# Replica loads issued in the order of their products, and masked rows laid out with the numbers of a sum side by side

### What is the reference?

```python
e = jnp.stack([tbl_0[ids[:, 0]], ..., tbl_38[ids[:, 38]]], axis=1)   # 512 x 39 x 16
Xi = X0 = e
for W, b in ((W0, b0), (W1, b1), (W2, b2)):                            # 128 outputs each
    Wr = W.reshape(H, F0_, Fi)
    Xi = jnp.einsum('hjk,bjd,bkd->bhd', Wr, X0, Xi) + b[None, :, None]
    res.append(Xi.sum(axis=2))
h = jnp.concatenate([jnp.concatenate(res, axis=1), dense_ctx], axis=1)
h = jnp.maximum(h @ W_top1 + b_top1, 0.0)
h = jnp.maximum(h @ W_top2 + b_top2, 0.0)
y = h @ W_top3
```

### Which lines change?

Within a step, `load_rep` is called in another order: load 0, then load 7 (the stack), then loads 1 to 6. In step 0 the same two loads are issued as before (6 and 7), now 7 first. The buffer `masked`, between `keep_row` and `sum_rows`, is laid out with the ten candidates `l` innermost instead of the 16 numbers `d`, so `keep_row` writes with a stride and `sum_rows` reads without one.

```diff
                 wait(sp, z_ready, (NT0 + 1) * (s - 1))
-                for t in range(0 if s > 0 else 1 + SPREAD, 2 + NT0):
-                    load_rep(s, t)
+
+                for t in (0, 1 + S, *range(1, 1 + NT0)):
+                    if s > 0 or t > SPREAD:
+                        load_rep(s, t)
...
                 nc.vector.tensor_tensor(
-                    masked[:, i % 3, 0:n * LOD].rearrange("p (f l d) -> p f l d", f=n, l=LO),
+                    masked[:, i % 3, 0:n * LOD].rearrange("p (f d l) -> p f l d", f=n, l=LO),
...
                 nc.vector.tensor_reduce(emb[:, every(SMALL_GROUPS[i])],
-                                        masked[:, i % 3, 0:n * LOD].rearrange("p (f l d) -> p f d l", f=n, l=LO),
+                                        masked[:, i % 3, 0:n * LOD].rearrange("p (f d l) -> p f d l", f=n, l=LO),
                                         AX.X, ALU.add).then_inc(small_made, 1)
```

### What did one profiled run look like?

The page is one execution under the profiler, slowest core; times in us unless marked ns, Lnnn a source line. Parts: engine busy times, 40 slices in busy tenths (PEclk is TensorE's granted clock), DMA queues, the critical chain, the costliest instruction groups (busy, mean ns, idle before and its releaser), DMA issues.

```text
span 718.6 us, 10597 instructions
## 1 busy us (share of the span) xinstructions
PE 679.0 (94%) x2757; PEld 498.2 (69%) x2757; DVE 589.5 (82%) x2025; ACT 369.9 (51%) x1088; POOL 424.4 (59%) x396
## 2 busy tenths in 40 slices
PE   3897899999799999997999999999799999999998
PEld 2855576777577777776677776777577777768583
DVE  7666899999799999987895599999699999999400
ACT  2445365675446474756263164766446464646303
POOL 6458578647778787558687178545345454546400
PEclk8899899999999999999899999999999999999999
DMA  8623231002332220012231020002322212000000
GB/s 171 263 55 82 74 91 50 2 1 72 91 79 77 62 58 4 1 43 80 77 84 47 16 79 18 1 5 74 86 78 75 59 48 78 0 1 2 0 1 0
DMA packets 31274, 39.27 MB, mean 55 GB/s; under 512 B 11256, under 2 KB 16525, under 8 KB 30958
## 3 DMA queue, kind: packets, MB, share of 16 engines
q1 hardware_dynamic: 25280, 36.66, 17.2%
q0 software_dynamic: 4352, 1.12, 1.9%
q10 hardware_dynamic: 1582, 0.82, 0.8%
HBM read 10.09 MB, written 0.00 MB: 14 GB/s over the span
## 4 chain that ended last, share of the span: by engine, by line
PE 63%; DVE 14%; SPq 13%; DMA 4%; issue 3%; ACT 1%; DVEq 0%
PE y_ps L475 14%; PE y_ps L477 13%; PE y_ps L476 13%; SPq L350 12%; PE acc L457 11%; DVE prod L777 10%; PE z_ps L491 5%; PE g_ps L484 3%; DMA g_sum<-in_L_rec_W 2%; PE y_ps L599 2%; DVE z_ring L734 1%; DMA rep<-x_sb 1%; DVE x_tail L751 1%; DVE z L755 1%; SPq L332 1%
## 5 line engine op out<-in xcount | busy, mean ns | idle before, releaser
L777 DVE SCALAR_TENSOR_TENSOR prod<-y_ps,x_p,prod 128x128 f32<-128x128 f32 x1600 | 434.9, 340 | 41.4 <-PE y_ps L477 38.7
L928 ACT ACTIVATE prod<-y_ps,x_p 128x128 f32<-128x128 f32 x768 | 219.0, 368 | 265.1 <-PE y_ps L477 263.1
L475 PE MATMUL y_ps<-w_head,x_head 128*128 128x512 f32 (+1 forms) x640 | 304.3, 476 | 4.4 <-DVE prod L777 4.3
L386 POOL TENSOR_TENSOR prod<-prod 128x896 f32<-128x896 f32 x64 | 140.8, 2200 | 188.4 <-DVE prod L777 187.7
L476 PE MATMUL y_ps<-w_tail,x_head 128*128 128x512 f32 (+1 forms) x640 | 251.3, 393 | 0.0
L477 PE MATMUL y_ps<-w_head,x_tail 128*128 128x512 f32 (+1 forms) x640 | 250.4, 391 | 0.0
L376 POOL DMA_INDIRECT emb<-in_tbl,idx x136 | 137.6, 1011 | 50.7 <-issue 30.2
L475 PEld LDWEIGHTS y_ps<-w_head,x_head 128*128 128x128 f32 x640 | 121.8, 190 | 60.1 <-DVE prod L777 20.2
L476 PEld LDWEIGHTS y_ps<-w_tail,x_head 128*128 128x128 f32 x640 | 121.6, 190 | 43.8 <-issue 21.2
L477 PEld LDWEIGHTS y_ps<-w_head,x_tail 128*128 128x128 f32 x640 | 121.2, 189 | 26.4
L457 PE MATMUL acc<-z_ring,w_tiles 128*128 128x512 f32 x192 | 103.2, 623 | 18.3 <-DVE z_ring L734 18.3
(11 more groups left out here) (99 smaller groups left out, 326.0 us busy)
## 6 DMA issues: line engine op xcount, KB each, us to landing
rep<-x_sb SPq DMA_DIRECT2D x273, 78.0 KB
g_sum<-in_L_rec_W SPq DMA_DIRECT2D x2, 2496.0 KB, 12.9
rep<-x_sb SPq DMA_DIRECT2D x46, 64.0 KB, 2.0
emb<-in_tbl,idx POOLq DMA_INDIRECT x136, 3.1
rep<-x_sb SPq DMA_DIRECT2D x90, 22.0 KB
rep<-x_sb SPq DMA_DIRECT2D x15, 58.0 KB
rep<-in_W_top SPq DMA_DIRECT2D x1, 768.0 KB, 4.7
z_ring<-in_L_rec_W SPq DMA_DIRECT2D x1, 760.5 KB, 5.7
```

The costliest lines, as they stand in the source:

```text
L386: nc.gpsimd.tensor_tensor(buf[:, 0:7], buf[:, 0:7], buf[:, 7:14], ALU.add).then_inc(pool_done, 1)
L475: pe.matmul(dst, head, wh, start=True, stop=False)
L777: nc.vector.scalar_tensor_tensor(lane, src, x0_scalar(t, j), lane, ALU.mult, ALU.add).then_inc(dve_done, 1)
L928: nc.scalar.activation(prod[:, t % 2, i], y_ps[(t * BANKS + k) % SLOTS][:, m * H:(m + 1) * H], ACT.Copy, scale=x0_scalar(t, j)).then_inc(a ...
```

### How fast was the old version?

| | before |
|---|---|
| median of 3 runs | 721.16 us (720.57 to 721.33) |
| profiled execution, its own time | 720.37 us |
| its span in the trace | 718.6 us |
| TensorE (PE) busy | 679.0 us (94%) |
| VectorE (DVE) busy | 589.5 us (82%) |
| GpSimd (POOL) busy | 424.4 us (59%) |
| ScalarE (ACT) busy | 369.9 us (51%) |
| mean granted TensorE clock | 0.976 of full |
| chain that ended last | PE 63%, DVE 14%, SPq (SyncE's queue) 13%, DMA 4% |
| VectorE's first-layer products idle for a replica load | 17.3 us, 5 times, longest 5.4 |
| TensorE's first-layer matmuls idle for such a product | 18.3 us, 7 times, longest 6.0 |

### What was expected?

Bound by TensorE where the change acts, except in four stalls whose waits run through SyncE's issue of replica loads; 721.2 - 7.9 - 13.2 - 0.3 + 0.5 = 700.3 us, predicted as 700.5, range 696 to 706.

### Did it help?

The edit saved 3.1% of the run time.

The kernel went from 721.25 us (median of 4 runs, 720.57 to 723.41) to 699.36 us (median of 4, 698.79 to 700.52). The ratio is 0.9694, with a 95% interval of 0.967 to 0.9718. The forecast was 700.5 us, range 696 to 706.

A forecast was written before the change was run, and what follows sets the result against it.

The forecast's parts named there:

- All four waits would go: VectorE's first products after four stalls: the stack load, issued fifth, lands far earlier, later loads still arrive, so all stalls go.
- 6.0 us of idle time and 1.9 us of slow clock at step 1, less 0.5: First stall: gain of 6.0 us plus about 1.9 of slow clock; GpSimd's first tree holding VectorE's buffer may take back 0.5.
- 4.4 us at each of the other three boundaries, 13.2 in all: Other three stalls: 4.4 us gained each, less than 3.7 + 1.9, as TensorE would partly have waited for VectorE anyway.
- The slow clock, read from 2.07 us for a pair of matmuls against 0.86: Behind each stall, TensorE's first pair of matmuls took 2.07 us against 0.86 later, read as a lower granted clock.
- 0.3 us at the first step: The first step's own stack load, moved up, was to gain 0.3 us.
- Masked rows: nothing: Seven short multiplies and sums at 20 to 31 us: sums may shorten, strided writes lengthen, VectorE waits 2.50 us anyway; 0.

### Why was the prediction right, and where it was off?

The main cause is the place of one small load. In steps 1, 4, 8 and 12, VectorE's first product needed the replicas of the 32-row stack, which SyncE issued last of 31 loads, one about every 0.79 us; VectorE waited 5.43, 3.65, 3.66 and 3.93 us for it and TensorE stood still behind VectorE. With that load issued fifth, all four waits are gone, and so is the slow clock that followed three of them. The kernel went from 721.25 to 699.36 us, ratio 0.9694 (0.967 to 0.9718). With only the order of the loads changed, it took 701.62 us (697.39 to 705.63), and the trace shows the same times at steps 4, 8 and 12 and a better one at step 1 (60.30 us from the stack's product of step 0 to that of step 2, against 61.51); with only the masked rows changed, the ratio was 0.9991 (0.9971 to 1.0011). Moving the load up by only three places shortened the waits by 2.0 to 2.5 us each, about three issues of 0.79, and the kernel took 705.75 us.

Point by point:

- **All four waits would go.** Right, the fourth too, which was assumed and not read (3.93 us before). The sum of VectorE's idle time for replica loads at these products fell from 17.3 us to none, and none of the later loads came late, though each now stands behind the stack load.
- **6.0 us of idle time and 1.9 us of slow clock at step 1, less 0.5.** This step was too high: the trace shows 3.1 us, 3.4 with the new order at this step alone and 4.35 with the loads alone. The forecast saw that GpSimd's first tree of sums (four sums, one after the other) would be close, but took the danger to be the buffer that the tree sets free, worth 0.5 us. No wait for that buffer shows. What happened was a collision. VectorE's product, which reads both operands from SBUF, was taken up just after GpSimd's first sum had begun, and took 2.61 us instead of 0.67; TensorE idled 2.42 us again, and its granted clock was 0.76 and 0.82 in the two stretches of 4 us that followed. That slow clock is not bound to the collision: with the loads alone the product took 2.60 us and TensorE idled the same 2.42 us, but the clock stayed at 1.00. With four gathers moved from ahead of the tree to behind it, the product took 0.67 us and the same stretch 3.1 us less.
- **4.4 us at each of the other three boundaries, 13.2 in all.** Mis-sized the other way: 5.0, 6.3 and 5.7 us, 17.0 in all. I had cut 3.7 + 1.9 = 5.6 us to 4.4 on the ground that TensorE would partly have waited for VectorE anyway. It did not: of 3.7 us of idle time 0.27 is left. The uncut 5.6 would have been right for the mean; the single gains differ with how long the slow clock lasted. With the new order at these steps alone the kernel took 703.02 us, and the trace shows 17.1 us gained.
- **The slow clock, read from 2.07 us for a pair of matmuls against 0.86.** The conclusion is right (granted clock 0.53 behind the first wait), the comparison is not: 0.86 us was a pair's part of the chain. In the timeline, where the 2.07 was read, a pair at the full clock takes 1.13.
- **0.3 us at the first step.** Not found in this trace: the first stack product no longer waits for its load (0.62 us before), but starts at 45.10 us against 45.07. VectorE's products there wait for TensorE's row spreading (3.6 us in four waits, 2.9 before), and in this execution the weight load was issued 1.45 us later, which may be why. The three other traces with the stack load moved up at the first step have that product at 43.28 to 43.67 us, the two with the old order and a full clock at 44.73 and 44.82; their weight loads were issued earlier too (15.01 to 15.42 us against 15.62 and 15.78), so what the order gives there stays open.
- **Masked rows: nothing.** Right, and for both reasons given. Sums fell from 0.96 to 0.63 us, strided multiplies rose from 0.66 to 1.01, and there were 2.9 us of idle time behind them.

So the mechanism was right, but that the sum, 20.9 us, came so near the 20.1 of the trace (21.9 between the medians) is luck: the two mis-sized terms lay on opposite sides, 4.3 us too much at step 1 (7.4 against 3.1) and 3.8 too little at the chunk boundaries.

On the collision, the Trainium skill ("SBUF — State Buffer", section "Who interferes with whom") says that a VectorE instruction with two SBUF inputs contends with a GpSimd instruction that reads SBUF, and that the one issued second is blocked until the first is done, rather than both being slowed. The traces agree: the long product ended 0.57 us after GpSimd's sum did (70.97 and 70.40 us), which is about its own 0.67 us, while six of VectorE's second-layer instructions, which read one operand in PSUM, took 1.64 us from 75.79 us, partly next to GpSimd's following first sum: 0.27 us each, where 14 of them took 3.70 us, 0.26 each, from 63.10 us with no such sum running.

On the clock, the Trainium skill says that the gate in front of the array knows two rates, 1.2 and 2.4 GHz, and falls to the lower one when TensorE has idled ("TensorE: Matmul & The Clock Gate", section "What's actually happening"). The rows agree: in the kernel before, the 4 us behind the 6.01 us of idle time show a granted clock of 0.53, and 0.79 to 0.90 is the mean of 8 us that hold some of either rate. The length of an idle time alone does not decide it in these rows: behind 1.5 us the clock stayed at 1.00 three times, behind 3.7 us and more it fell each time, and behind 2.4 us it fell in two executions and stayed in a third.

### What carries over to other kernels?

Where a queue issues many small loads for one stage, read which of them the first consumer needs and where in the queue it stands: each issue ahead of it makes it land one issue interval later (0.79 us here), and three places fewer shortened the waits by 2.0 to 2.5 us. Price a wait of TensorE with the slow clock behind it, here 5.0 to 6.3 us for 3.7 to 4.0 of idle time; the part of it that is clock can go before the wait is gone, as it did at three of four waits with the load moved up by three places. When a stall goes, look at what other engines did during it: GpSimd's sums had run inside the stall for free, and met VectorE's work once it was closed. The price was 1.9 us, and 3.1 where the clock fell as well.

### What did the runs show that I had not expected?

- A VectorE product of 0.67 us takes up to 2.61 us when it starts inside a GpSimd sum. Shorter overlaps were there all along: before, the stack product of step 5 took 1.13 us from 224.80, begun inside a GpSimd sum from 224.65 to 225.38, and ended 0.55 us after it; after, it took 1.15 in the same place. GpSimd pays too: in the tree that collided, its second and third sums took 1.33 and 1.29 us, against 0.99 and 0.72 in the kernel before.
- TensorE's clock can fall at the start with TensorE busy. In the profiled execution of the kernel with only the masked rows changed, the windows of 4 us from 40 us are:

```profile
40.00:44.00 4.00, 4.00 (x12) 1.93 (x11) 2.19 (x6) 0.82 (x3) 2.98 (x4) 0.75 0.34 83
44.00:48.00 4.00, 4.00 (x5) 0.99 (x5) 0.89 (x3) 2.48 (x5) 3.08 (x4) 0.50 0.22 42
48.00:52.00 4.00, 4.00 (x5) 0.99 (x5) 0.68 (x2) 0.00 (x0) 3.08 (x4) 0.50 0.38 85
```

The kernel before shows 1.00 in the same windows. TensorE counts as busy in all three, and in the 16 us ahead of them it was busy 14.1 us, against 13.7 in the kernel before, so the trace shows no idle time to put the fall down to. The Trainium skill ("TensorE: Matmul & The Clock Gate", section "What's actually happening") has the rate follow from how busy the array has been of late; in these rows no fall in busy time goes with it. VectorE began the second-layer work at 60.20 us there instead of 54.66, so the stack load had landed when VectorE came for it at 71.53, and the wait at step 1 was absent: two losses covered each other, and the span was still 717.0 us. Why the clock fell in this execution and not in others stays open; it may be part of the wide spread of the runs, which was not tried.
- Writing 480 numbers with a stride cost VectorE as much (0.35 us a multiply) as reading them without one saved (0.33 us a sum).
